# Softmax over heads: one plane quarter on GpSimd, the inverse total in PSUM, row-tiled scores, and a turn more between sum and use

## What was changed

The key, query and value data are the same. Four things are different. GpSimd multiplies the third quad of every group by the inverse total; VectorE keeps the other three. The inverse total is written twice by ScalarE, once over the total in PSUM (which VectorE's multiplications read) and once to SBUF (which GpSimd's read), so that the column sum of a group waits for VectorE's multiplications of the group before. The two planes of a slot are an even and an odd head, their score matmuls use 64 rows each of the array (rows `64*e` on), and the matmuls that subtract the maximum alternately go ahead of and behind them. The column sum, the inverse and the scalings of a group fall into the turn after its exponentials: three groups are rounded ahead, and VectorE's order in a turn is the maxima of group g+2, the additions of group g+1, the scalings of group g.

```diff
--- before.py
+++ after.py
@@ -815,14 +815,19 @@
     K_BUFS = 3
 
     def turns():
-        yield from (("R", 0, j) for j in range(SL))
-        yield from (("R", 1, j) for j in range(HALF))
+        yield from (("R", g, j) for g in range(3) for j in range(SL))
         for g in range(-1, GROUPS):
             yield from (("E", g + 1, j) for j in range(SL) if g + 1 < GROUPS)
-            yield from (("R", g + 2, j) for j in range(HALF, SL) if g + 2 < GROUPS)
-            yield from (("R", g + 3, j) for j in range(HALF) if g + 3 < GROUPS)
+            yield from (("R", g + 3, j) for j in range(SL) if 0 <= g and g + 3 < GROUPS)
 
     number = {fill: i for i, fill in enumerate(turns())}
+
+    def first_of(j):
+
+        return 8 * (j // HALF) + j % HALF
+
+    def places(j):
+        return slice(first_of(j), first_of(j) + 5, 4)
 
     with ExitStack() as stack:
         s = Scope(nc, stack, "hs")
@@ -832,6 +837,7 @@
         mx = s.sb("maxima", [P, 2, CW], BF16)
         ex = s.sb("exps", [P, 2, HEADS, CW])
         part = s.sb("part_sums", [P, 8, CW])
+        four = s.sb("four_sums", [P, 4, CW])
         log = s.sb("log_total", [P, CW])
         rtot = s.sb("r_total", [P, CW])
         slot = s.ps("slot", [P, SLOTS, 2, CW])
@@ -848,15 +854,29 @@
         totalled = s.sem("totalled")
         logged = s.sem("logged")
         inverted = s.sem("inverted")
+        copied = s.sem("inverted_copied")
         scaled = s.sem("scaled")
+        pool_scaled = s.sem("pool_scaled")
         accumulated = s.sem("accumulated")
         out_copied = s.sem("out_copied")
         out_projected = s.sem("out_projected")
         x_added = s.sem("x_added")
 
         ADDS = 3
+        POOL_QUAD = 2
+        DVE_QUADS = [r for r in range(QUADS) if r != POOL_QUAD]
 
         with nc.Block(no_gpsimd_drain=True) as block:
+            @block.gpsimd
+            def _(pool):
+                for g in range(GROUPS):
+                    pool.wait_ge(copied, g + 1)
+                    if g + 1 < GROUPS:
+                        pool.wait_ge(added, ADDS * (g + 2))
+                    e = ex[:, g % 2, 4 * POOL_QUAD:4 * POOL_QUAD + 4]
+                    nc.gpsimd.tensor_tensor(e, e, rtot[:, None, :].broadcast_to([P, 4, CW]),
+                                            ALU.mult).then_inc(pool_scaled, 1)
+
             @block.sync
             def _(sp):
                 def load_keys(g):
@@ -880,7 +900,7 @@
                         sp.wait_ge(k_loaded[g % K_BUFS], 32 * (g // K_BUFS + 1))
                         load_keys(g + K_BUFS)
                     if g + 2 < GROUPS:
-                        sp.wait_ge(accumulated, g + 1)
+                        sp.wait_ge(accumulated, QUADS * (g + 1))
                         sp.wait_ge(v_loaded[g % 2], 16 * (g // 2 + 1))
                         load_values(g + 2)
 
@@ -895,13 +915,31 @@
                     if kind == "E" and j == 0:
                         pe.wait_ge(tree, 4 * g + 4)
                     sl = slot[:, no % SLOTS]
-                    for e in range(2):
-                        h = head_at(2 * j + e)
-                        last = nc.tensor.matmul(sl[:, e], k_tile[:, g % K_BUFS, h], q_stack[:, h // 2, chunk(g // NT)],
-                                                start=True, stop=kind == "R")
-                        if kind == "E":
+                    maxima_first = kind == "E" and j % 2 == 0
+
+                    def less_maxima():
+                        for e in range(2):
                             last = nc.tensor.matmul(sl[:, e], const["neg_ident_bf"][:], mx[:, g % 2],
-                                                    start=False, stop=True)
+                                                    start=maxima_first, stop=not maxima_first)
+                        return last
+
+                    def scores():
+                        for e in range(2):
+                            h = head_at(first_of(j) + 4 * e)
+                            rows = slice(64 * e, 64 * e + KROWS)
+                            last = nc.tensor.matmul(sl[:, e], k_tile[rows, g % K_BUFS, h],
+                                                    q_stack[rows, h // 2, chunk(g // NT)],
+                                                    start=not maxima_first, stop=maxima_first or kind == "R")
+                        return last
+
+                    if kind == "R":
+                        last = scores()
+                    elif maxima_first:
+                        less_maxima()
+                        last = scores()
+                    else:
+                        scores()
+                        last = less_maxima()
                     last.then_inc(filled, 1)
 
                 def values(g, r):
@@ -909,40 +947,42 @@
                         pe.wait_ge(v_loaded[g % 2], 16 * (g // 2 + 1))
                         if g % NT == 0 and g:
                             pe.wait_ge(out_copied, g // NT)
-                    pe.wait_ge(scaled, QUADS * g + r + 1)
+                    if r == POOL_QUAD:
+                        pe.wait_ge(pool_scaled, g + 1)
+                    else:
+                        pe.wait_ge(scaled, len(DVE_QUADS) * g + DVE_QUADS.index(r) + 1)
                     for j in range(4):
                         last = nc.tensor.matmul(acc[32 * j:32 * j + 32], v_pad[:, g % 2, 4 * r + j], ex[:, g % 2, 4 * r + j],
                                                 start=(g % NT == 0 and r == 0), stop=(g % NT == NT - 1 and r == QUADS - 1),
                                                 skip_group_check=True)
-                    if r == QUADS - 1:
-                        last.then_inc(accumulated, 1)
-
-                def sum_up(g):
-                    pe.wait_ge(added, ADDS * (g + 1))
-                    if g:
-                        pe.wait_ge(logged, g)
-                    for i in range(4):
-                        last = nc.tensor.matmul(total[:], const["ident"][:], part[:, i], start=(i == 0), stop=(i == 3))
-                    last.then_inc(totalled, 1)
-
-                for j in range(SL):
-                    fill("R", 0, j)
-                for j in range(HALF):
-                    fill("R", 1, j)
-                for g in range(-1, GROUPS):
-                    if g + 1 < GROUPS:
-                        for j in range(SL):
+                    last.then_inc(accumulated, 1)
+
+                def sum_up(g, i):
+                    if i == 0:
+                        pe.wait_ge(added, ADDS * (g + 1))
+                        if g:
+                            pe.wait_ge(copied, g)
+                            pe.wait_ge(scaled, len(DVE_QUADS) * g)
+                    last = nc.tensor.matmul(total[:], const["ident"][:], four[:, i], start=(i == 0), stop=(i == 3))
+                    if i == 3:
+                        last.then_inc(totalled, 1)
+
+                for g in range(3):
+                    for j in range(SL):
+                        fill("R", g, j)
+                for g in range(-1, GROUPS + 1):
+                    for j in range(SL):
+                        if g + 1 < GROUPS:
                             fill("E", g + 1, j)
-                    for j in range(HALF):
-                        if g + 2 < GROUPS:
-                            fill("R", g + 2, HALF + j)
-                        if g >= 0:
-                            values(g, j)
-                    if g + 3 < GROUPS:
-                        for j in range(HALF):
+                        if j in (1, 2, 3) and g >= 1:
+                            values(g - 1, j)
+                        if j >= HALF and 0 <= g < GROUPS:
+                            sum_up(g, j - HALF)
+                    for j in range(SL):
+                        if g + 4 <= GROUPS + 2 and g + 3 < GROUPS and g >= 0:
                             fill("R", g + 3, j)
-                    if g + 1 < GROUPS:
-                        sum_up(g + 1)
+                        if j == 5 and 0 <= g < GROUPS:
+                            values(g, 0)
                 for c in range(NC):
                     pe.wait_ge(out_copied, c + 1)
                     if c == 0:
@@ -959,47 +999,44 @@
                     act.wait_ge(filled, no + 1)
                     if g >= 2 and j == 0:
                         act.wait_ge(tree, 4 * (g - 2) + 4)
-                    nc.scalar.activation(rounded[:, g % 2, 2 * j:2 * j + 2], slot[:, no % SLOTS],
+                    nc.scalar.activation(rounded[:, g % 2, places(j)], slot[:, no % SLOTS],
                                          ACT.Copy).then_inc(read, 1)
 
                 def exponentiate(g, j):
                     no = number["E", g, j]
                     act.wait_ge(filled, no + 1)
-                    if g >= 2 and j == 0:
-                        act.wait_ge(accumulated, g - 1)
-                    nc.scalar.activation(ex[:, g % 2, 2 * j:2 * j + 2], slot[:, no % SLOTS], ACT.Exp,
+                    if g >= 2 and j % HALF == 0:
```

(57 more changed lines are left out.)

## The program it belongs to

```python
def _L1_attn_a_ref(x, Wq, bq, Wk, bk, Wv, bv, Wo, bo):   # x: (1, 2048, 128)
    H, D = 16, 8
    q = (x @ Wq.T + bq).reshape(B, S, H, D)
    k = (x @ Wk.T + bk).reshape(B, S, H, D)
    v = (x @ Wv.T + bv).reshape(B, S, H, D)
    scores = jnp.einsum('bqnd,bknd->bnqk', q, k) / jnp.sqrt(jnp.float32(D))
    attn = jax.nn.softmax(scores, axis=1)
    out = jnp.einsum('bnqk,bknd->bqnd', attn, v)
    return out.reshape(B, S, E) @ Wo.T + bo
```

## Baseline

| what | value |
|---|---|
| time, median of three runs | 3227.91 us (3226.06 to 3250.82) |
| profiled execution: its own time | 3236.82 us |
| profiled execution: span of the trace | 3235.0 us, mean granted TensorE clock 0.928 |
| busy share of the span: PE / DVE / ACT / POOL | 85% / 73% / 51% / 17% |
| 2000 to 2400 us, in the loop over groups: PE / DVE / ACT / POOL busy of 400 us | 359.77 / 389.05 / 315.75 / 0.00 us |
| granted TensorE clock in that stretch | 1.00 |
| one values block of four matmuls there, on the timeline | 1.07 us |
| maximum tree, its four steps on VectorE, mean | 2284, 1225, 692 and 425 ns |
| logarithm and inverse on ScalarE, mean | 597 and 629 ns |

### Profiler output for the unedited kernel

One profiled execution on the slowest core, in us unless ns is written; L12 is line 12 of the kernel. 1 busy time (PEld: TensorE's weight loads), 2 busy tenths in 40 slices (PEclk: granted clock), 3 DMA queues, 4 the chain that ended last, 5 costly groups with the idle time before them and its releaser, 6 DMA issues. The chain is left out here.

```text
span 3235.0 us, 34960 instructions
## 1 busy us (share of the span) xinstructions
PE 2750.0 (85%) x12219; PEld 1160.9 (36%) x12325; DVE 2354.6 (73%) x1975; ACT 1654.3 (51%) x2066; POOL 539.9 (17%) x369
## 2 busy tenths in 40 slices
PE   6999998989899997764398998888889889886697
PEld 3444444444444443332033333332223323333353
DVE  4656565656566553553299999999999999996767
ACT  2344433444343432222377777777777877772101
POOL 1343434434343431002000000000000000000011
PEclk7899999999999997787699999999999999997798
DMA  1000000000000001002300000000000000000000
GB/s 51 6 2 5 1 5 1 5 6 0 6 0 6 1 1 70 1 0 81 109 23 24 19 22 23 23 23 23 24 23 23 23 22 19 24 18 13 0 1 13
DMA packets 73991, 59.85 MB, mean 18 GB/s; under 512 B 56865, under 2 KB 60705, under 8 KB 73121
## 3 DMA queue, kind: packets, MB, share of 16 engines
q1 hardware_dynamic: 73024, 55.33, 5.8%
q10 hardware_dynamic: 864, 3.15, 0.5%
HBM read 49.94 MB, written 11.53 MB: 19 GB/s over the span
## 5 line engine op out<-in xcount | busy, mean ns | idle before, releaser
L900 PE MATMUL hs_slot<-l1a_q_stack,hs_k_tile 128*128 128x512 bf16 x1942 | 650.4, 382 | 179.2 <-DMA hs_k_tile<-k_scratch 84.7
L1034 DVE TENSOR_TENSOR hs_exps<-hs_exps,hs_r_total 128x2048 f32<-128x2048 f32 x256 | 569.5, 2287 | 37.6 <-ACT hs_r_total L979 37.6
L547 ACT ACTIVATE aa_probs<-aa_slot 128x1024 f32<-128x1024 f32 (+1 forms) x320 | 283.5, 893 | 548.7 <-PE aa_slot L456 287.7
L962 ACT ACTIVATE hs_rounded<-hs_slot 128x1024 bf16<-128x1024 f32 x512 | 501.0, 1050 | 84.9 <-PE hs_slot L900 84.9
L970 ACT ACTIVATE hs_exps<-hs_slot 128x1024 f32<-128x1024 f32 x512 | 476.3, 1052 | 53.2 <-PE hs_slot L903 53.2
L900 PEld LDWEIGHTS hs_slot<-l1a_q_stack,hs_k_tile 128*128 128x128 bf16 x2048 | 173.8, 98 | 626.3 <-issue 223.1
L903 PE MATMUL hs_slot<-hs_maxima,net_w_neg_ident_bf 128*128 128x512 bf16 x1024 | 388.9, 380 | 2.3
L470 PE MATMUL aa_acc_y<-aa_probs,aa_values 128*64 128x512 f32 (+3 forms) x1280 | 314.0, 572 | 0.0
L454 PE MATMUL aa_slot<-aa_q_hi,aa_k_stack 128*128 128x512 f32 (+3 forms) x640 | 289.4, 452 | 10.9 <-DVE net_x L676 7.1
L1025 DVE TENSOR_TENSOR hs_part_sums<-hs_exps 128x2048 f32<-128x2048 f32 x128 | 287.3, 2285 | 7.9 <-ACT hs_exps L970 7.9
L665 DVE TENSOR_REDUCE aa_part_max<-aa_slot 128x1 f32<-128x1024 f32 (+7 forms) x256 | 238.7, 984 | 72.1 <-PE aa_slot L434 72.0
(11 more groups left out here) (206 smaller groups left out, 3168.6 us busy)
## 6 DMA issues: line engine op xcount, KB each, us to landing
hs_v_padded<-v_scratch SPq DMA_DIRECT2D x64, 256.0 KB, 2.9
hs_k_tile<-k_scratch SPq DMA_DIRECT2D x128, 96.0 KB, 3.0
l_w_ff_tw<-in_ff_tw SPq DMA_DIRECT2D x2, 2048.0 KB, 10.2
v_scratch<-ph_values_padded SPq DMA_DIRECT2D x1, 4096.0 KB, 20.9
part_scratch<-ph_parts SPq DMA_DIRECT2D x6, 512.0 KB, 4.0
k_scratch<-part_scratch SPq DMA_DIRECT2D x12, 256.0 KB
l1a_q_stack<-part_scratch ACTq DMA_DIRECT2D x12, 256.0 KB
aa_weights<-in_aa_pairs SPq DMA_DIRECT2D x8, 320.0 KB, 2.7
```

The lines of the kernel that those rows point to most:

```text
L547: nc.scalar.activation(probs_of(sec, c, kt)[:, :, a:], sl[:, :, a:], ACT.Exp, scale=1.0 / 8.0).then_inc(act_read, 1)
L900: last = nc.tensor.matmul(sl[:, e], k_tile[:, g % K_BUFS, h], q_stack[:, h // 2, chunk(g // NT)], start=True, stop=kind == "R")
L962: nc.scalar.activation(rounded[:, g % 2, 2 * j:2 * j + 2], slot[:, no % SLOTS], ACT.Copy).then_inc(read, 1)
L1034: nc.vector.tensor_tensor(e, e, rtot[:, None, :].broadcast_to([P, 4, CW]), ALU.mult).then_inc(scaled, 1)
```

## Measured

Run time went up by 6.9%.

The change made the kernel slower: 3500.04 us (median of four runs, 3455.5 to 3544.68) beside 3226.98 us for the kernel before. The ratio is 1.069, with a 95% interval of 1.0622 to 1.0758. Single executions of the changed kernel differ by almost 3%: two longer ones, that of the profile (3536.87 us) among them, had a mean granted TensorE clock of 0.847 and 0.843 over the span and are left out of the ratio, and three shorter ones (3447.99 to 3463.21 us, the lowest of which is not in the median) had 0.862 to 0.866.

What follows compares the result with a forecast made beforehand. VectorE was taken to bound the loop at 20.8 us a group; afterwards a three-engine loop of about 19.0 us nearly binds. Saving 115 us over 64 groups, less about 12 us for the ends, gave 3125 us, range 3075 to 3205.

Steps and rivals of the forecast that it cites:

- VectorE loses one scaling and nothing slows the rest: Group loop: one 2.29 us scaling leaves VectorE, whose work falls from 20.6 to 18.3 us a group; PSUM operand costs nothing.
- The feared contention: GpSimd's multiplication holds VectorE up: two of three scalings 1.3 us longer each, loop 21.6 us, time about 3290 us.
- The three-engine loop: Last exponential, two additions (4.6 us), two scalings (4.6), values block (1.1), eight exponentials (7.4): 17.7 us, about 19.0 with 1.3 more.
- the allowance: Estimated 1.3 us in the loop for values and column sums (592 ns a matmul) between the exponential fills, plus handovers.
- The clock was named as a danger: Second danger: a lower TensorE clock while it idles through the roundings; granted 1.00 throughout before; no time given.
- The ends: Outside the loop's steady turns: the longer start and the extra turn at the end give back about 12 us.

## Looking back

### Why the prediction was wrong

**The main cause of the loss is the new order, the turn between sum and use, and not what it carries.** With the old order on every engine, but GpSimd's quarter, the inverse in PSUM and row tiling all kept, the kernel took 3101.2 us, a ratio of 0.9555 to the kernel before; with the new order as well it took 3500.04 us as the median, and the ratio is 1.069. The loop's period was 20.79 us before, 18.48 with the old order and the other parts, and 25.43 in the profiled execution with all of the change. A turn of the new order at full clock, seen with extra score matmuls in the roundings, took 22.50 us, 4.0 us more than one of the old order with the same other parts.

**VectorE loses one scaling and nothing slows the rest: right.** The forecast left VectorE 18.3 us a group. With the old order and the other parts it was busy for 388.34 of 400 us, 17.9 us of each period of 18.48, and scalings took 2279 to 2283 ns beside GpSimd's 4546 to 4556 ns. The feared contention, priced at 3290 us, did not come. The Trainium skill, "GPSIMD Engine Reference", section "1. Specifications", says that GpSimd contends for SBUF with VectorE instructions that have two SBUF inputs; the scalings have one of their two inputs in PSUM, and the trace agrees as far as it goes: in the turn of the profiled execution that is shown, GpSimd's product (2211.23 to 2215.77) lies within the three scalings (2211.01 to 2217.68), and no VectorE instruction with two SBUF inputs ran beside it.

**The three-engine loop was seen, but its TensorE part was mis-sized: this step failed.** The prediction added two additions, two scalings, a values block and eight exponentials of 7.4 us to 17.7 us, and allowed 1.3 us for everything that stands between the fills, 19.0 us in all. That full-clock turn took 22.50 us, so that the allowance should have been 4.8: the eight exponentials took 10.9 us, 3.5 more than back to back, and the values block stood about 1.3 us behind other work of TensorE. In the profiled execution the exponentials took 11.2 us, with TensorE busy for 11.15 of them. The prediction put a column sum at 592 ns, one record; 512 records for 64 groups of four sums are two for each sum, and the eight of a group had lasted 3.70 us in the kernel before too, about 0.9 us a sum. Nor did the 1.3 us follow from its own price, by which four sums alone come to 2.4 us; why they should mostly be hidden, it did not say. With the extra score matmuls kept and three of the four sums left out, a turn at full clock fell from 22.50 to 19.80 us. The Trainium skill, "FP8 and Floating Point Precision", section "TensorE Precision Notes", gives true float32 four passes through the array. The traces agree: 0.9 us a sum is about four times the 0.21 us at which the bfloat16 matmuls of 512 columns follow each other in the kernel before, here on its timeline with the sums of one group:

```profile
2199.66 0.38 PE L900 MATMUL hs_slot<-l1a_q_stack,hs_k_tile 128*128 128x512 bf16 x1
...
2199.87 0.38 PE L903 MATMUL hs_slot<-hs_maxima,net_w_neg_ident_bf 128*128 128x512 bf16 x1
...
2213.47 3.70 PE L925 MATMUL hs_total<-hs_part_sums,net_w_ident 128*128 128x512 f32 x8 [0.62 <-DVE hs_part_sums L1028]
```

**Moving the sums elsewhere within this order gave little, and the trace shows why.** Put behind the exponentials, with the extra matmuls kept, they left the exponential part, but the second addition then waited 2.4 us a group for them; the kernel took 3374.79 us, where 3150 to 3190 had been expected, and a turn at full clock 22.15 us, hardly less than 22.50. In the order of before, the sums and the inverse run while VectorE makes the maximum tree, which needs neither; in the new order, behind the exponentials, only one addition of VectorE, 2.3 us, ran beside them.

**The clock was named as a danger, and given no time.** The prediction noted that the loop had run at 1.00. It ran at 0.80 in the profiled execution of the change: after TensorE had been busy for 1.76 of 7.00 us during the roundings, the next 7.8 us were granted 0.50, and there the fills and the values block that the exponentials wait for took twice as long (a values block 1.94 us, not 1.07). The difference of 25.43 and the 22.50 us of a full-clock turn, 2.9 us a group, is an estimate of what this cost in that execution; in one of 3455.5 us, 81 us shorter, it would be about 1.6 us, if all of the difference lies in the loop. The low clock is a result of the order: with the old one, row tiling and all, TensorE was busy for 362.90 of 400 us and the clock stayed at 1.00. Nor does it explain the loss by itself: at full clock a turn is still 1.7 us longer than before, and with row tiling undone the loop's clock rose to 0.89 while the time rose to 3514.1 us (a ratio of 1.0834 beside 1.069). The Trainium skill, "TensorE: Matmul & The Clock Gate", section "HAM oscillation — how this bites in real kernels", describes a matmul kernel that waits for data between bursts and begins each burst at the low clock. The trace agrees in the low start, 0.50 behind the roundings of the turn shown, but not in the gap: TensorE still had short matmuls in that wait, 1.76 us of 7.00.

**The ends were priced too low, by some 7 us.** The prediction gave back 12 us for the longer start and the extra turn. From this attention's first score matmul to its first logarithm took 31.8 us before (1584.8 to 1616.6) and 44.4 us after (1573.4 to 1617.8), and the tail was 6.0 us longer: 18.6 us together. That the first logarithm came only 1.2 us later was luck, since the stages ahead, which the change does not touch, were done 11.4 us sooner in this profiled execution.

What stays open: how much of the remaining 1.3 us between a full-clock turn with one sum (19.80 us) and the old order (18.48 us) is the wait of the exponentials for the values product of the same turn; no run gave the exponentials a third buffer, which would show it. Why the clock fell in some turns with the extra score matmuls and not in others is open too.

### What to carry to other kernels

Taking work from the busiest engine pays only if the order still lets that engine run without a wait: before moving a stage to another turn, look for what it was hidden under. Where a loop through several engines becomes the limit, price every instruction that stands in program order between its links, by the time from the start of its block to the end on the timeline, not by one record. And where a change thins out TensorE's work, ask what the clock will be when the loop next needs TensorE.

### What was not expected of the hardware

The clock fell even where the array was kept busier: with the score matmuls of the roundings repeated, TensorE was busy for 4.43 of 7.10 us in one turn and the following 7 us were still granted 0.55, while other turns of the same execution ran at 1.00 from end to end; turns of one kernel differed by this between 22.5 and 25.4 us. GpSimd's product of 2048 elements a partition took about 4.55 us (4546 and 4556 ns with the new and the old order), twice VectorE's 2.28 us, and beside it VectorE's scalings, with one operand in PSUM, did not lengthen.
